# Ordering GpSimd's key normalization behind x_lo, the edge column's own signal, half-height key copies, and a doubled angle table

**Trace summary.** How to read it: one execution, slowest core, us unless ns; L and a number is a source line. 1 busy time by engine, 2 the same in 40 slices (tenths; PEclk the granted TensorE clock), 3 DMA queues, 4 the chain that set the end, 5 groups by cost and what they waited for, 6 DMA issues and landing times. The chain is left out here.

```text
span 509.3 us, 14327 instructions; the slowest of 8 cores (506.0 to 509.3 us)
## 1 busy us (share of the span) xinstructions
PE 480.4 (94%) x5123; PEld 359.6 (71%) x5123; DVE 430.9 (85%) x913; ACT 433.6 (85%) x884; POOL 262.5 (52%) x244
## 2 busy tenths in 40 slices
PE   6999999999899999999988799999999999999995
PEld 6554444454688878888766677788878888887773
DVE  6879999966788998998867789989999998999662
ACT  3658988888889989999979889899999999988764
POOL 4506000034676755677526676566766766656500
PEclk9999999999999999999999899999999999999998
DMA  8449600000422431243521326312435231433210
GB/s 226 118 118 271 206 1 2 3 1 1 123 71 76 110 84 46 82 126 83 151 66 42 79 70 191 84 50 80 125 84 141 75 84 45 128 84 84 57 30 11
DMA packets 22997, 44.67 MB, mean 88 GB/s; under 512 B 4944, under 2 KB 7264, under 8 KB 22640
## 3 DMA queue, kind: packets, MB, share of 16 engines
q1 hardware_dynamic: 21728, 41.90, 30.2%
q0 software_dynamic: 480, 1.40, 0.9%
q10 hardware_dynamic: 720, 0.46, 0.4%
HBM read 19.23 MB, written 0.13 MB: 38 GB/s over the span
## 5 line engine op out<-in xcount | busy, mean ns | idle before, releaser
L1154 POOL TENSOR_TENSOR rotn<-rot,rnorm 128x512 f32<-128x512 f32 x81 | 84.0, 1047 | 42.0 <-ACT rnorm L1395 41.3
L1150 POOL TENSOR_TENSOR rot<-rot 128x512 f32<-128x512 f32 x40 | 51.2, 1279 | 64.5 <-DVE rot L1206 64.4
L800 ACT ACTIVATE prob<-ps_e 128x512 f32<-128x512 f32 x128 | 69.3, 597 | 5.9 <-PE ps_e L918 3.9
L714 DVE TENSOR_REDUCE part<-banks 128x2 f32<-128x1024 f32 x55 | 64.3, 1219 | 2.2 <-PE banks L868 1.6
L1490 PE MATMUL banks<-w_hi,x_hi 128*128 128x512 f32 x120 | 56.7, 472 | 5.6 <-issue 4.6
L1415 ACT ACTIVATE kT<-turns,halves 128x512 f32<-128x512 f32 x84 | 53.4, 695 | 9.7 <-PE turns L1479 8.6
L1206 DVE TENSOR_TENSOR rot<-banks,tab 128x256 f32<-128x256 f32 x156 | 58.0, 412 | 0.0
L1203 DVE TENSOR_TENSOR rot<-banks,tab 128x512 f32<-128x512 f32 x78 | 53.2, 682 | 4.4 <-POOL tab L1137 2.2
L1479 PE MATMUL turns<-ident,rotn 128*128 128x128 f32 x328 | 47.0, 276 | 5.8 <-POOL rotn L1154 3.8
L1143 POOL TENSOR_TENSOR rot<-rot 128x512 f32<-128x512 f32 x38 | 48.0, 1281 | 4.4 <-DVE rot L1206 4.4
L1490 PE MATMUL banks<-w_hi,x_lo 128*128 128x512 f32 x120 | 47.5, 396 | 0.0
(11 more groups left out here) (196 smaller groups left out, 1152.7 us busy)
## 6 DMA issues: line engine op xcount, KB each, us to landing
big<-big SPq DMA_DIRECT2D x120, 128.0 KB, 2.4
w_raw<-in_lqkv SPq DMA_DIRECT2D x18, 512.0 KB, 4.3
big<-big SPq DMA_DIRECT2D x80, 64.0 KB, 2.0
wo_sb<-in_lwo SPq DMA_DIRECT2D x6, 512.0 KB, 6.8
w_sb<-in_lw SPq DMA_DIRECT2D x6, 384.0 KB, 7.3
ks<-w_hi SPq DMA_DIRECT2D x6, 256.0 KB, 5.3
w_sb<-in_lw SPq DMA_DIRECT2D x6, 192.0 KB, 7.4
xin<-in_x_all SPq DMA_DIRECT2D x4, 256.0 KB, 5.6
```

What stands on the lines that cost most here:

```text
L714: dve.tensor_reduce(part[:, n % 2, i // CHUNK, :, i % CHUNK:i % CHUNK + 1], ps_s[:, u % SRING], AX.X, ALU.max).then_inc(v_max, 1)
L800: act.activation(prob[:, u % PSLOTS], ps_e[:, ESLOT["exp", u] % ERING], ACT.Exp, scale=GD ** -0.5).then_inc(a_exp, 1)
L1150: pool.tensor_tensor(rot[:, 1, HEADS[h]], rot[:, 1, HEADS[h]], rot2[:, 1, HEADS[h]], ALU.add).then_inc(g_addk[h], 1)
L1154: pool.tensor_tensor(rotn[:, part, HEADS[h]], rot[:, part, HEADS[h]], rnorm[:, part, HEADS[h]].unsqueeze(2).broadcast_to([P, PAIRS, HD]), ...
```

**Timings so far.**

- time, median of 3 runs: 510.47 us (509.95 to 511.16)
- profiled execution, span of its slowest core (core 1): 509.3 us
- spans of the 8 cores: 506.0 to 509.3 us
- granted TensorE clock of core 1: 0.992
- PE busy: 480.4 us (94%)
- PEld busy: 359.6 us (71%)
- VectorE (DVE) busy: 430.9 us (85%)
- ScalarE (ACT) busy: 433.6 us (85%)
- GpSimd (POOL) busy: 262.5 us (52%)

**Task.**

```python
x = L0_attn_x                                   # (1, 2048, 128)
xn = layernorm(x)
s = attention(xn, Wq, Wk, Wv, Wo, bo)           # 16 heads of 8, all 2048 keys
f = xn
for i in range(6):                              # local attention and feed-forward
    f = attn_layer(shift_tokens(f), Wqkv[i], q_scale[i], k_scale[i], Wo[i]) + f
    f = ffn_layer(shift_tokens(f), ln_g[i], ln_b[i], W1[i], b1[i], W2[i], b2[i]) + f
out = x + s * silu(f)

def attn_layer(x, Wqkv, qs, ksc, Wo):           # 16 heads of 64, windows of 32 tokens
    q, k, v = heads(x @ Wqkv)
    q, k = l2norm(q) * qs, l2norm(k) * ksc
    q = q * cos * scale + rotate_half(q) * sin * scale
    k = k * cos / scale + rotate_half(k) * sin / scale
    return local_attention(q, k, v) @ Wo        # own window and the one before, masked softmax

def shift_tokens(t):                            # the upper 64 features come from the token before
    a, s = split(t, 2, -1)
    return concatenate([a, pad(s)[:-1]], -1)
```

**Change tried.**

- GpSimd's normalization of the first half of the keys of step n waits, but for the first and last step, until VectorE has written x_lo of step n + 1.
- The residual of the tile before the core's own ones gives its signal `v_x` without the edge column; that column is written by an instruction of its own, `edge_x`, behind the split of x, with a signal of its own, and the step that reads it waits for it.
- The copies of the turned keys write only the 64 rows that are wanted, by plain copies, where all 128 rows were written, scaled by a column of ones and zeros (`halves`, now gone); the other rows are zeroed once.
- The scaled angle table has two places, chosen by the step's parity; GpSimd makes it behind the normalization of the queries, where it was made at the end of the step, and waits for the readers of two steps before, where it waited for those of one.

```diff
...
             "tiny": keep("tiny", [P, 2]),
-            "halves": keep("halves", [P, 2]),
             "YS": keep("YS", [P, BUF + 1]),
...
             "x_lo": keep("x_lo", [P, P], F32R),
-            "tab": keep("tab", [P, 4, HD]),
+            "tab": keep("tab", [P, 2, 4, HD]),
             "clamped": keep("clamped", [P, 2, NH]),
...
                 dve.wait_ge(eye_in, 16)
-                dve.tensor_reduce(first["halves"][:], ident[:].rearrange("p (h c) -> p h c", h=2), AX.X,
-                                  ALU.add).then_inc(v_const, 1)
                 dve.tensor_scalar(first["center"][:], ident[:], -1.0 / DIM, None, ALU.add).then_inc(v_const, 1)
...
             pool.wait_ge(par, 16 * PARAMS)
-            pool.tensor_tensor(first["tab"][:], params["rope_sb"][:, WORK[0][1]], params["scales"][:, :, 0, :],
+            pool.tensor_tensor(first["tab"][:, 0], params["rope_sb"][:, WORK[0][1]], params["scales"][:, :, 0, :],
                                ALU.mult).then_inc(first["g_tab"], 1)
...
                 dve.tensor_tensor(first["rot"][:, part, heads], x,
-                                  first["tab"][:, 2 * part].unsqueeze(1).broadcast_to([P, PAIRS, HD]), ALU.mult)
+                                  first["tab"][:, 0, 2 * part].unsqueeze(1).broadcast_to([P, PAIRS, HD]), ALU.mult)
                 for a, b in ((0, hh), (hh, 0)):
                     last = dve.tensor_tensor(first["rot2"][:, part, heads, a:a + hh], x[:, :, b:b + hh],
-                                             first["tab"][:, 2 * part + 1, a:a + hh].unsqueeze(1).broadcast_to([P, PAIRS, hh]),
+                                             first["tab"][:, 0, 2 * part + 1, a:a + hh].unsqueeze(1).broadcast_to([P, PAIRS, hh]),
                                              ALU.mult)
...
                 for h in BOTH:
-                    need(pool, v_rotq[h], at(n - 1))
-                    need(pool, v_rotk[h], kv(n - 1))
-                pool.tensor_tensor(tab[:], rope_sb[:, t], scales[:, :, l, :], ALU.mult).then_inc(g_tab, 1)
+                    need(pool, v_rotq[h], at(n - 2))
+                    need(pool, v_rotk[h], kv(n - 2))
+                pool.tensor_tensor(tab[:, n % 2], rope_sb[:, t], scales[:, :, l, :], ALU.mult).then_inc(g_tab, 1)
 
...
                 need(pool, p_tk[h], kv(n - 1))
+                if h == 0 and 0 < n < STEPS - 1:
+                    pool.wait_ge(v_xlo, kv(n + 1))
                 normalize(1, h, g_mulk[h])
...
             run(((normalize_k, 1, 2, kv), (split_share, None, 2, kv), (add_q, 0, 1, at), (add_q, 1, 1, at),
-                 (add_k, 0, 1, kv), (normalize_q, 0, 1, at), (normalize_q, 1, 1, at), (normalize_k, 0, 1, kv),
-                 (add_k, 1, 1, kv), (table, None, 0, kv)))
+                 (add_k, 0, 1, kv), (normalize_q, 0, 1, at), (normalize_q, 1, 1, at), (table, None, 0, kv),
+                 (normalize_k, 0, 1, kv), (add_k, 1, 1, kv)))
 
...
                     dve.wait_ge(v_x, fed(WORK.index((l - 1, t))))
+                    if t == LAST_BEFORE + 1:
+                        dve.wait_ge(v_edge, 2 * l)
                 for h in BOTH:
...
                                   ALU.subtract).then_inc(v_xlo, 1)
-
-            def rotate(part, ps, h, done):
+                if n == 1:
+                    for s, rows in enumerate((HIGH, LOW)):
+                        dve.memset(kT[rows, :, s, WIN:P], 0.0).then_inc(v_const, 1)
+
+            def rotate(n, part, ps, h, done):
                 x3 = ps[:, h, :].rearrange("p (h d) -> p h d", d=HD)
...
                 dve.tensor_tensor(rot[:, part, HEADS[h]], x3,
-                                  tab[:, 2 * part].unsqueeze(1).broadcast_to([P, PAIRS, HD]), ALU.mult)
+                                  tab[:, n % 2, 2 * part].unsqueeze(1).broadcast_to([P, PAIRS, HD]), ALU.mult)
                 for a, b in ((0, hh), (hh, 0)):
                     last = dve.tensor_tensor(rot2[:, part, HEADS[h], a:a + hh], x3[:, :, b:b + hh],
-                                             tab[:, 2 * part + 1, a:a + hh].unsqueeze(1).broadcast_to([P, PAIRS, hh]),
+                                             tab[:, n % 2, 2 * part + 1, a:a + hh].unsqueeze(1).broadcast_to([P, PAIRS, hh]),
                                              ALU.mult)
...
                 need(dve, g_mulq[h], at(n - 1))
-                rotate(0, qvp, h, v_rotq[h])
+                rotate(n, 0, qvp, h, v_rotq[h])
 
...
                 need(dve, g_mulk[h], kv(n - 1))
-                rotate(1, ks, h, v_rotk[h])
+                rotate(n, 1, ks, h, v_rotk[h])
 
...
                                                 in1=YS[LOW, c + a:c + P], op0=ALU.add, op1=ALU.add)
-                if t == LAST_BEFORE:
-                    dve.wait_ge(v_edge, l + 1)
-                    last = dve.tensor_tensor(XS[HIGH, c + P:c + P + 1], edge[HIGH], YS[HIGH, c + P:c + P + 1], ALU.add)
                 last.then_inc(v_x, 1)
+
+            def edge_x(n):
+                l, t = WORK[n]
+                if t != LAST_BEFORE:
+                    return
+                c = (t + 1) * P
+                dve.wait_ge(v_edge, 2 * l + 1)
+                dve.tensor_tensor(XS[HIGH, c:c + 1], edge[HIGH], YS[HIGH, c:c + 1], ALU.add).then_inc(v_edge, 1)
 
...
                  (divide, 1, 4, at), (sum_k, 0, 3, kv), (residual_x, None, 5, fed), (split_x_high, None, 2, kv),
-                 (split_x_low, None, 2, kv), (rotate_k, 1, 3, kv), (sum_q, 1, 2, at), (sum_q, 0, 2, at),
+                 (split_x_low, None, 2, kv), (edge_x, None, 5, fed), (rotate_k, 1, 3, kv), (sum_q, 1, 2, at), (sum_q, 0, 2, at),
                  (rotate_q, 0, 2, at), (residual_y, None, 4, at), (rotate_q, 1, 2, at), (maxima, 0, 3, at),
...
                 need(act, a_kT[h], kv(n - 1))
-                act.wait_ge(v_const, 11)
+                act.wait_ge(v_const, 10)
                 act.activation(kT[:, PAIR[h], :, 0:WIN], kT[:, PAIR[h], :, P:P + WIN], ACT.Copy,
...
                 act.wait_ge(p_tk[h], kv(n))
-                act.wait_ge(v_const, 11)
+                act.wait_ge(v_const, 10)
                 act.wait_ge(a_carry[h], kv(n))
-                for s in BOTH:
-                    last = act.activation(kT[:, PAIR[h], s, WIN:WIN + P], turns[:, h, :].rearrange("p (q t) -> p q t", t=P),
-                                          ACT.Copy, scale=halves[:, s:s + 1])
+                for s, rows in enumerate((LOW, HIGH)):
+                    last = copy(kT[rows, PAIR[h], s, WIN:WIN + P], turns[rows, h, :].rearrange("p (q t) -> p q t", t=P))
                 last.then_inc(a_kT[h], 1)
...
                 pe.wait_ge(v_rotk[h], kv(n))
-                pe.wait_ge(v_const, 11)
+                pe.wait_ge(v_const, 12)
                 m = mask_b[:, 0 if WORK[n][1] == LAST_BEFORE + 1 else 1, :].unsqueeze(1).broadcast_to([P, PAIRS, KEYS])
```

More of the change, by code:

```diff
@@ L994, in stage_d @@
             "scales", "gcol", "bcol", "b2col", "b1col", "rope_sb", "cscale", "mask_f", "keepcol"))
-        vtile, vwin, mask_b, ident_b, mean_w, center, eps, tiny, halves, YS, x_hi, x_lo, tab, v_xhi, v_xlo, v_const, g_tab = (
-            first[n] for n in ("vtile", "vwin", "mask_b", "ident_b", "mean_w", "center", "eps", "tiny", "halves", "YS", "x_hi",
+        vtile, vwin, mask_b, ident_b, mean_w, center, eps, tiny, YS, x_hi, x_lo, tab, v_xhi, v_xlo, v_const, g_tab = (
+            first[n] for n in ("vtile", "vwin", "mask_b", "ident_b", "mean_w", "center", "eps", "tiny", "YS", "x_hi",
                                "x_lo", "tab", "v_xhi", "v_xlo", "v_const", "g_tab"))
```

**Effect.** Faster: a run takes 1.2% less time than it did.

| | before | after |
|---|---|---|
| time, median of 4 runs each | 510.82 us (509.95 to 511.24) | 504.45 us (504.27 to 504.87) |
| ratio after / before, 95% interval | | 0.9882 (0.9866 to 0.9898) |
| span of the slowest core, profiled execution | 509.3 us (core 1) | 502.7 us (core 0) |
| spans of the 8 cores | 506.0 to 509.3 us | 500.9 to 502.7 us |

The change makes the kernel 1.2% faster, 6.4 us by the medians, where 3.5 us were forecast; 504.45 us lies at the lower end of the range, 0.15 us inside it.

A forecast was written before the change was run, and what follows sets the result against it. TensorE, busy 94% of the span, was taken as the limit. Unstretched x_lo 3.5 us plus table and copies 0.5 gave 4.0 us on this core, taken as 3.5 for the slowest: 507.0 us, range 504.3 to 509.9.

The forecast's parts named there:

- the term for the table: Angle table's second place: ends VectorE's waits, 3.6 us in all, before a non-limiting engine; 0.5 us together with key copies.
- x_lo stretched by GpSimd: Before the projections: GpSimd's new wait lets x_lo go first, four stretched calls times 0.88 us, about 3.5 us back.
- The later start of the normalization costs nothing: GpSimd's key normalization starts some 0.3 us later in those steps; its TensorE turn comes behind two projections, so no cost.
- The way to a slower kernel that the forecast named: GpSimd idles where x_lo follows the key norms; keys late in most of 20 steps, 513 us; chance of slower 0.12.
- The edge column lies in the same 3.8 us of TensorE's idle time: The earlier edge signal falls in TensorE's 3.8 us idle before the projections; no gain of its own was added.
- The key copies lose their scale operand and half of their partitions, not their length: Key copies, 693 ns each, were to keep their length; 0.5 us for them and the table together.

**Why the prediction was right, and where it was too small.**

The main cause of the measured outcome is the wait that makes GpSimd begin the keys' normalization behind x_lo: alone in the old kernel it makes it 4.1 us faster (ratio 0.9919, 0.9906 to 0.9932), and the changed kernel without it is 4.3 us slower than with it. The second cause is the angle table's new place in GpSimd's order, worth 2.4 us alone (0.9952, 0.9937 to 0.9967). The whole change gives 6.4 us (0.9882, 0.9866 to 0.9898). The forecast was 507.0 us, 3.5 us faster, with 504.3 to 509.9 us as its range; 504.45 us was measured, which is inside by 0.15 us only. The direction and the main mechanism held; the term for the table was far too small.

- **x_lo stretched by GpSimd, about four calls of 0.88 us, 3.5 us in all.** Right in mechanism, in the price of a call, and in the count for most cores. x_lo is a subtraction of two tensors in SBUF; begun 0.01 us behind GpSimd's normalization it took 1.17 us in place of 0.29, and TensorE stood still for 1.02 us. With the wait alone the step interval behind a stretched call fell from 18.39 to 17.55 us. Five of the eight cores had four such calls, and the median core gained 3.4 us between its first and last x_lo. The slowest core had five: one near 180 us, ahead of the 190 us from which they were counted, and one near 285 us, behind a dip of its clock to 1.2 GHz with which another 0.9 us went. It gained 5.1 us there, and the time of the slowest core fell by 4.1. The Trainium skill, page "SBUF — State Buffer", section "Who interferes with whom", says that a VectorE instruction with two SBUF inputs contends with a GpSimd instruction that reads SBUF, and that the order of issue decides which of the two is blocked. The traces agree in both orders: a late x_lo ends 0.14 to 0.15 us behind the normalization in all 35 stretched calls of the eight cores, an x_lo that was 0.01 us early took its 0.29 us and the normalization 1.19 in place of 1.04, and the rotations, which read one input from PSUM, kept their 0.68 to 0.69 us beside it.

- **The later start of the normalization costs nothing.** Right, though it starts 0.5 us later in those steps and not 0.3: 0.46 us behind the start of x_lo, where it was 0.02 to 0.08 us ahead of it. The way to a slower kernel that the forecast named was GpSimd idle behind its new wait, and the keys' turn late. With the wait alone GpSimd does sit idle before the normalization, 43.0 us in 17 waits for x_lo, but it had waited 41.3 us for the norms there before, and TensorE's waits for the normalized keys came to 6.4 us in 20, against 7.2 us in 19.

- **The edge column lies in the same 3.8 us of TensorE's idle time.** Here a step was missed, though it changed the sum little: the column isn't a small gain by itself but decides who collides. In the old kernel four of the five stretched x_lo of the slowest core were in steps where the column's add and the step to x_hi, 0.19 us, stood in front. With the column alone moved, x_lo began 0.09 to 0.25 us ahead of the normalization in these steps and took 0.29 us, and yet the kernel was 2.5 us slower (1.0049, 1.0035 to 1.0064): the add of one column was caught in its place in all five calls, 0.89 to 0.98 us in place of 0.16, also in the one edge step in which x_lo had escaped before, and one more x_lo was stretched in another step. Only the wait protects both: the normalization then begins late enough that the add has begun, and it takes 0.16 us again. So the wait's two figures aren't the same effect: 4.1 us in the old kernel is x_lo, and 4.3 us in the changed one is chiefly the add, 0.70 to 0.76 us in each of five steps. With the wait in place, the column's move is worth 0.6 us by the medians, with intervals that overlap.

- **The table's second place ends VectorE's waits, but in front of an engine that isn't the limit; 0.5 us for it and the copies together.** This is the step that failed: the term was mis-sized, with 2.4 us measured for the table alone. Of the 3.6 us that were taken for VectorE's waits for the table, 1.9 were put down to it. And VectorE was the wrong reader to look at. GpSimd made the table, 0.73 us, between the last add and the second normalization of the keys, and TensorE's turn of those keys waits for that normalization: 7.2 us in 19 steps before, 2.8 us in 2 with the table moved. TensorE's matmuls lost 5.1 us at that place over the 20 steps of a core before, and 1.5 us with the table moved. Typical steps became 0.2 to 0.3 us shorter (for instance 17.29 to 17.07 us). Against that stands a loss at the start: there the table's move brings two normalizations beside x_hi and x_lo of the second step, which take 1.02 and 1.03 us, and TensorE stands still for 0.92 us; with the table alone the first interval between x_lo grew from 15.14 to 15.93 us.

- **The key copies lose their scale operand and half of their partitions, not their length.** Wrong in length, right in worth: a copy went from 693 to 590 ns (which of the two shortens it isn't shown), and the copies alone gave 1.0002 (0.9993 to 1.0012), nothing.

- **What stays open.** The wait's 4.1 us and the table's 2.4 us add up to 6.5 us, but the changed kernel with the edge column put back, which has both, is only 5.3 us faster by its ratio (0.9897, 0.9879 to 0.9916). Part of that may be the slowest core's clock: between first and last x_lo the median core gains 3.4 us by the wait, 2.0 by the table and 4.9 by both with the copies, so 0.5 us are missing there. In that trace the second step interval of core 1 takes 17.20 us where the table alone gave 17.04, and the changed kernel without the wait has it at 17.19. What these two have in common beyond the table is the new key copies. That they cost this 0.1 to 0.2 us in some steps is argued from the traces; the changed kernel without them was not tried.

**What to carry to other kernels.**

Look at every VectorE instruction on the critical path that takes two SBUF inputs or is a cast in SBUF, and at what GpSimd starts within a few tenths of a microsecond of it; a wait of GpSimd on the last such instruction can be cheaper than the race, where its own consumer has slack. Moving a tiny instruction out of the path can put it into a collision, so move it together with the wait that protects it. And price work on a "free" engine by the consumers of what stands behind it in its queue: here not the reader of the table but TensorE, waiting for the normalization that the table held up.

**What the runs showed of the hardware that was not expected.**

The length of a VectorE instruction hardly matters once it is caught. With the edge column alone moved, an add of 64x1 elements, 156 ns by itself, took 885 to 984 ns when it began behind a GpSimd instruction of 1.04 us; it lost as much as the subtraction of 128x128, which went from 293 to 1030 and up to 1171 ns. Nor does a lead have to be long: in the old kernel a start 0.01 us earlier or later decided which of the two was stretched, at a price of 0.88 us for a late x_lo and 0.15 us for a late normalization. The cast of x_hi, with one input in SBUF, is caught as well: in the changed kernel it took 1.02 us at the start of the pipeline in place of 0.23. The Trainium skill, page "SBUF — State Buffer", section "Who interferes with whom", counts copies and casts among what can take the pair of ports that VectorE shares with GpSimd; the 1.02 us agree with that.
